# A chain of six layers on eight cores: activations turned in halves, mixing after the turn, a reordered attention, and gathered rows summed by accumulating transposes

## The edit

The same mathematics with another order and other operands, behind the first layer alone. (1) Every layer norm reads a copy of X in SBUF, and writes `ybuf` in two halves; in four of the five layers TensorE transposes the upper 16 bits of each half as bf16, and the low part separately. (2) In `mix` the activation is transposed in fp32, ScalarE copies it with a gap for the token before, and VectorE mixes the turned tensor, in place of 32 matmuls with shift matrices. (3) In the attentions q and k stay fp32, v is made behind the scores; the 16 matmuls of `four` move ahead of the second attention, the two `row` matmuls behind the turn of `mlp`. (4) ScalarE's sums of absolute values of `proj` 0 to 2 move ahead of the softmax of the first attention. (5) `win` runs qj, kj, qi, ki; three scaled copies of the gathered rows are written, and 12 fp32 transposes accumulate their sum in PSUM, once for each of two states.

```diff
@@ layer norm, VectorE
-                dve.tensor_scalar(ybuf[:], bank, mv[:, 0:1], nw[:, 1:2], ALU.subtract, ALU.mult).then_inc(y_ready, 1)
+                if nth:
+                    dve.wait_ge(x_copied, nth)
+                for half in range(2):
+                    sl = slice(2 * half * P, (2 * half + 2) * P)
+                    dve.tensor_scalar(ybuf[:, sl], X[:, sl], mv[:, 0:1], nw[:, 1:2], ALU.subtract, ALU.mult).then_inc(y_ready, 1)
@@ turn_y, TensorE
-                turned(bank, ybuf).then_inc(banks.ready(("y", name)), 1)
+                for half in range(2):
+                    bank = take(("y", name, half), False).bitcast(BF16)
+                    pe.wait_ge(y_ready, y_count(name, half))
+                    for k in (2 * half, 2 * half + 1):
+                        sl = slice(k * P, (k + 1) * P)
+                        ins = pe.transpose(bank[:, sl], high_part(ybuf)[:, sl], ident_high)
+                    ins.then_inc(banks.ready(("y", name, half)), 1)
@@ attention, TensorE
-                product(v_bank, (name, "v"), yT, waits, first=False).then_inc(banks.ready((name, "v")), 1)
...
-                            for i, (lq, lk) in enumerate(((0, 0), (0, 1), (1, 0))):
-                                ins = pe.matmul(bank[half, keys], qT[lq][f, m, t], kT[lk][f, m, t], start=n == 1 and i == 0,
...
+                            ins = pe.matmul(bank[half, keys], qf[f, m, t], kf[f, m, t], start=n == 1,
+                                            stop=n == 1 or m >= KC - 2 and b == NB - 1)
                     ins.then_inc(banks.ready(key), 1)
-                if n == 1:
-                    bank = take("four")
...
+                row(v_bank, 0, 2 * n + 1, True)
+                wait_loaded(pe, (name, "v"))
+                product(v_bank, (name, "v"), yT, waits, first=False).then_inc(banks.ready((name, "v")), 1)
@@ attention, ScalarE
-                keep_x(bank_of(("win", "out")) if n else psum[:, 7], name)
-                high(("y", name), yT[0])
...
+                keep_x(bank_of(("win", "out")) if n else psum[:, 7], (1, 3)[n])
+                high_y(name)
+                if n == 0:
+                    for i in range(3):
+                        abs_sum(1, i)
...
+                act.activation(warm[0:1], ident[0:1, 0:1], ACT.Exp)
+                for g in range(2):
+                    act.wait_ge(p_shifted, 2 * n + g + 1)
+                    act.activation(prob[:, g], prob[:, g], ACT.Exp, scale=AD ** -0.5).then_inc(p_exp, 1)
...
-                if n == 0:
-                    for i in range(2):
-                        abs_sum(1, i)
-                if n == 0:
-                    for i in range(2, 4):
-                        abs_sum(1, i)
@@ mix, VectorE
+            def mix(i, k):
+                return dve.scalar_tensor_tensor(out=mixed[i][:, k].rearrange("p (b s) -> p b s", b=NB), in0=step[:, k].rearrange("p (b s) -> p b s", b=NB),
+                                                scalar=col(("mu_k", "mu_r")[i], k), in1=moved[:, k, :, 0:S], op0=ALU.mult, op1=ALU.add)
+            for half in range(2):
+                dve.wait_ge(mix_moved, half + 1)
+                for k in (2 * half, 2 * half + 1):
+                    ins = dve.tensor_tensor(step[:, k].rearrange("p (b s) -> p b s", b=NB), moved[:, k, :, 1:S + 1], moved[:, k, :, 0:S], ALU.subtract)
+                c.link(ins)
+                mix(0, 2 * half)
+                mix(0, 2 * half + 1).then_inc(mix_high, 1)
@@ win, VectorE
+                for w in range(3):
+                    ins = dve.tensor_scalar(scaled_rows[w], win[:, w], expo[:, s, w:w + 1], None, ALU.mult)
+                ins.then_inc(comb_ready, 1)
...
+            lower_part(("win", "qj"), qjT)
             ternarise(1, 0)
...
+            products(0, "kj")
...
+            least_of(0)
+            lower_part(("win", "qi"), qiT)
+            rows_of_states(0)
+            ternarise(1, 1)
+            products(1, "ki")
+            least_of(1)
             lower_part(("comb", 0), combT[0])
+            rows_of_states(1)
             lower_part(("comb", 1), combT[1])
             ternarise(1, 2)
             ternarise(1, 3)
@@ win, TensorE
+            for s, x in enumerate(("vj", "vi")):
+                bank = take(("comb", s))
+                pe.wait_ge(comb_ready, s + 1)
+                for k in range(KC):
+                    for w in range(3):
+                        ins = pe.matmul(bank[:, k * P:(k + 1) * P], scaled_rows[w][:, k * P:(k + 1) * P], ident[:], is_transpose=True,
+                                        start=k + w == 0, stop=w == 2 and k == KC - 1)
+                ins.then_inc(banks.ready(("comb", s)), 1)
+                wait_loaded(pe, ("win", x))
+                ins = turned_product(cv_bank, ("win", x), combT[s], parts_of(("comb", s)), s)
```

More of the change, by code:

```diff
@@ L279, in build @@
         ones = sb("ones", [P, P])
-        shift = sb("shift", [P, P])
-        step = sb("step", [P, P])
+        y_low = sb("y_low", [P, D], BF16)
         causal = sb("causal", [P, S], BF16)
@@ L453, in build, with y_count, high_part @@
         LAYERS = ["z", "a0", "mix", "win", "a1", "mlp"]
+        LOW_LAYERS = ["a0", "win", "a1", "mlp"]
+        def y_count(name, half):
+            return 2 * LAYERS.index(name) + half
+        def high_part(x):
+            return x.bitcast(BF16).rearrange("p (n t) -> p n t", t=2)[:, :, 1]
         block = ctx.enter_context(nc.Block())
@@ L474, in turned_product @@
                     x = xT[1] if n == 1 else xT[0]
[L475 to L480, removed]
+                    if at == 1 and len(waits) == 3:
+                        waits[2]()
+                    for half in range(2):
+                        if n == 0:
+                            waits[0](half)
+                        elif half == 0:
+                            (waits[1], lambda: wait_low(pe, key))[n - 1]()
+                        for m in range(KC):
+                            sl = slice(m * P, (m + 1) * P)
+                            for k in (2 * half, 2 * half + 1):
+                                ins = pe.matmul(bank[:, sl], w[:, k, sl], x[:, k, :], start=not begun,
+                                                stop=at == 2 and half == 1 and m == KC - 1 and k == KC - 1 and part != 0)
+                                begun = True
                 return ins
@@ L630, in widen @@
                     else:
-                        ins = turned_product(bank, key, yT, (lambda: before.wait_high(pe, "z"), lambda: before.wait_freed(pe, "z")), order=(0, 1, 2))
+                        ins = turned_product(bank, key, yT, (lambda half: before.wait_high(pe, "z"), lambda: before.wait_freed(pe, "z")), order=(0, 1, 2))
                     ins.then_inc(bk.ready(key), 1)
@@ L650, in narrow @@
                         ins = product(psum[:, 7], key, (hid_high[:, quarter], hid_low[i]),
-                                      (lambda: None, lambda: pe.wait_ge(hid_low_ready, i)), first=False, last=False)
+                                      (lambda half: None, lambda: pe.wait_ge(hid_low_ready, i)), first=False, last=False)
                     else:
@@ L736, in attention @@
                             keys = slice(S * (NB * (m // 2) + b), S * (NB * (m // 2) + b) + S)
-                            for i, (lq, lk) in enumerate(((0, 0), (0, 1), (1, 0))):
-                                ins = pe.matmul(bank[half, keys], qT[lq][f, m, t], kT[lk][f, m, t], start=n == 1 and i == 0,
-                                                stop=i == 2 and (n == 1 or m >= KC - 2 and b == NB - 1))
+                            ins = pe.matmul(bank[half, keys], qf[f, m, t], kf[f, m, t], start=n == 1,
+                                            stop=n == 1 or m >= KC - 2 and b == NB - 1)
                     ins.then_inc(banks.ready(key), 1)
-                if n == 1:
-                    bank = take("four")
[L744 to L748, removed]
+                v_bank = take((name, "v"), False)
+                pe.wait_ge(rows_loaded, 16)
+                row(v_bank, 0, 2 * n + 1, True)
+                wait_loaded(pe, (name, "v"))
+                product(v_bank, (name, "v"), yT, waits, first=False).then_inc(banks.ready((name, "v")), 1)
                 sum_bank = take((name, "o"), False)
@@ L777, in _, with mixes @@
             attention("a0")
-            held.add(banks.at[("a0", "o")][0])
-            pe.wait_ge(mu_loaded, 16)
-            for i in range(2):
[L783 to L796, removed]
+            for half in range(2):
+                bank = take(("y", "mix", half), False)
+                pe.wait_ge(y_ready, y_count("mix", half))
+                for k in (2 * half, 2 * half + 1):
+                    ins = pe.transpose(bank[:, k * P:(k + 1) * P], ybuf[:, k * P:(k + 1) * P], ident[:])
+                ins.then_inc(banks.ready(("y", "mix", half)), 1)
+            def mixes(i):
```

(129 more changed lines are left out.)

208 lines of the change are left out of this document (94 added, 114 removed).

## What the kernel has to compute

```python
x = x + L0_xattn(layernorm(x), ctx, mask)        # 16 heads of 64 over 1601 keys, and a SiLU MLP
x = x + L0_attn(layernorm(x))                    # causal, 16 heads of 32   ("a0")
x = x + L0_ffn(layernorm(x))                     # "mix"
x = x + L1_xattn(layernorm(x), ctx, ids, ptrs)   # "win"
x = x + L1_attn(layernorm(x))                    # 16 heads of 32, no mask  ("a1")
x = x + L1_ffn(layernorm(x))                     # "mlp", ternary weights

# mix
x_prev = concat([zeros, x[:, :-1]])
xr = mu_r * x + (1 - mu_r) * x_prev;  xk = mu_k * x + (1 - mu_k) * x_prev
out = sigmoid(xr @ W_r.T) * (square(relu(xk @ W_k.T)) @ W_v.T)

# win: three rows of ctx per token, at ptr, ptr + 1, ptr + 2
sj = (h @ Wqj.T) . (win @ Wkj.T) / sqrt(512)     # [token, 3]; the first is replaced by a rule of the ids
aj = softmax(sj);  cj = sum_w aj[w] * (win[w] @ Wvj.T)
si, ai, ci likewise with Wqi, Wki, Wvi
out = (w0 * cj + w1 * ci) @ Wout.T * gain

# mlp: absmean(W) = sign(W) where |W| > mean|W| / 2, else 0
h = gelu(x @ absmean(W_fc).T);  h = layernorm(h) * ln_w + ln_b;  out = h @ absmean(W_proj).T
```

## Baseline

| | |
|---|---|
| device time, median of 3 | 260.44 us (260.12 to 260.48) |
| span of the profiled execution, slowest core | 276.9 us (cores 267.2 to 276.9) |
| mean granted TensorE clock, that core | 0.770 |
| busy: PE, DVE, ACT, POOL | 235.1, 141.1, 88.5, 128.0 us |
| the part behind the first layer | from 120.95 us to the end |
| DMA, 121 to 146 us | busy share 1.00, 271 GB/s |
| DMA, 146 to 156 us | busy share 0.90, 309 GB/s |
| DMA, 156 to 163 us | busy share 0.28, 107 GB/s |

### One profiled run, no edit

How to read it: one execution, slowest core, us unless ns; L and a number is a source line. 1 busy time by engine, 2 the same in 40 slices (tenths; PEclk the granted TensorE clock), 3 DMA queues, 4 the chain that set the end, 5 groups by cost and what they waited for, 6 DMA issues and landing times.

```text
span 276.9 us, 4292 instructions; the slowest of 8 cores (267.2 to 276.9 us)
## 1 busy us (share of the span) xinstructions
PE 235.1 (85%) x1702; PEld 156.8 (57%) x1702; DVE 141.1 (51%) x292; ACT 88.5 (32%) x126; POOL 128.0 (46%) x151
## 2 busy tenths in 40 slices
PE   7496399999999999978998899296279699987995
PEld 5495399999534443428655593192067295442451
DVE  1544534646475995540381514745885515433572
ACT  2114001203878644001316718209110113313330
POOL 8810016982397498059921727949923700000000
PEclk9889588888888888885866668668758778885788
DMA  3999999998849380399999707649800000000001
GB/s 99 330 267 222 352 338 318 335 354 278 296 135 321 150 302 6 89 347 285 210 276 337 250 0 237 218 135 331 271 26 1 0 2 2 0 2 0 0 2 38
DMA packets 9492, 49.58 MB, mean 179 GB/s; under 512 B 1560, under 2 KB 2586, under 8 KB 4091
## 3 DMA queue, kind: packets, MB, share of 16 engines
q1 hardware_dynamic: 9228, 48.47, 54.2%
q0 software_dynamic: 240, 0.79, 1.7%
HBM read 48.99 MB, written 0.26 MB: 178 GB/s over the span
## 4 chain that ended last, share of the span: by engine, by line
PE 68%; DVE 14%; DMA 9%; issue 3%; ACT 3%; SPq 2%; DVEq 0%
PE psum L479 17%; PE psum L490 12%; DMA scratch<-in_ctx_t 9%; PE psum L616 5%; PE psum L654 5%; PE psum L498 5%; PE psum L854 4%; PE psum L564 3%; PE psum L880 3%; PE psum L463 2%; PE psum L747 2%; DVE ybuf L1133 1%; DVE scratch L1464 1%; PE psum L770 1%; PE psum L791 1%
## 5 line engine op out<-in xcount | busy, mean ns | idle before, releaser
L1622 POOL TENSOR_TENSOR low<-ring 128x512 bf16<-128x512 f32 x80 | 83.7, 1078 | 81.2 <-DMA ring<-in_weights 62.5
L888 ACT ACTIVATE scratch<-psum 128x512 bf16<-128x512 f32 (+4 forms) x25 | 13.3, 545 | 58.7 <-PE psum L575 20.7
L479 PE MATMUL psum<-yT,ring 128*128 128x128 bf16 x320 | 26.1, 255 | 2.4 <-ACT yT L888 1.6
L479 PEld LDWEIGHTS psum<-yT,ring 128*128 128x128 bf16 x320 | 24.3, 117 | 3.9 <-issue 2.1
L498 PE MATMUL psum<-yTf,ring 128*128 128x128 f32 x192 | 25.8, 302 | 0.8 <-ACT yTf L888 0.8
L498 PEld LDWEIGHTS psum<-yTf,ring 128*128 128x128 f32 x192 | 25.3, 217 | 1.1 <-DMA ring<-in_weights 1.0
L1622 POOL TENSOR_TENSOR scratch<-ring 128x512 bf16<-128x512 f32 x16 | 19.2, 1226 | 5.4 <-DMA ring<-in_weights 5.4
L616 PE MATMUL psum<-scratch 100*128 100x512 f32 x32 | 19.2, 699 | 0.0
L490 PE MATMUL psum<-ring,scratch 128*128 128x512 bf16 x48 | 13.8, 433 | 3.8 <-DVE scratch L1346 2.1
L564 PE MATMUL psum<-win,scratch 128*100 128x128 f32 x64 | 9.8, 328 | 7.2 <-DMA scratch<-in_ctx_t 7.2
L463 PE MATMUL psum<-ident,ybuf 128*128 128x128 f32 x20 | 4.2, 350 | 12.9 <-DVE ybuf L1133 9.7
(11 more groups left out here) (226 smaller groups left out, 432.5 us busy)
## 6 DMA issues: line engine op xcount, KB each, us to landing
ring<-in_weights SPq DMA_DIRECT2D x36, 1024.0 KB, 8.6
scratch<-in_weights SPq DMA_DIRECT2D x6, 1024.0 KB, 14.2
scratch<-in_ctx SPq DMA_DIRECT2D x2, 800.0 KB
scratch<-in_ctx_t SPq DMA_DIRECT2D x2, 800.0 KB, 20.9
X<-in_x SPq DMA_DIRECT2D x1, 256.0 KB, 3.3
win<-in_gamma SPq DMA_DIRECT2D x1, 256.0 KB, 6.1
win<-in_wkv SPq DMA_DIRECT2D x1, 256.0 KB, 9.4
tokens<-ybuf SPq DMA_DIRECT2D x1, 256.0 KB, 2.0
```

The costliest lines, as they stand in the source:

```text
L479: ins = pe.matmul(bank[:, sl], w[:, k, sl], x[:, k, :], start=at + m + k == 0 and part != 1, stop=at == 2 and m == KC - 1 and k == KC - 1 ...
L888: return act.activation(dst, src, ACT.Copy)
L1622: ins = pool.tensor_tensor(low_of(unit)[:, k], whole(unit)[:, k], high_of(unit)[:, k], ALU.subtract)
```

## Measured

The kernel now needs 5.5% more time.

| | before | after |
|---|---|---|
| device time, median of 4 runs | 260.33 us | 274.77 us |
| ratio after / before | | 1.0547 (95% interval 1.0522 to 1.0571) |

The change makes the kernel 14.4 us slower; the forecast was 257.5 us.

A forecast was written before the change was run, and what follows sets the result against it. Behind the first layer, a single chain of TensorE alternating with layer-norm and softmax stretches was taken to bound the kernel. Terms: +8.7 - 11.2 = -2.5 us, leaning further for the clock: 257.5 us, between 251.5 and 262.0.

The forecast's parts named there:

- The stall in the first attention: First attention: sums wait for loads landing near 147.7 us; net about +8 us, plus 0.7 for TensorE's clock.
- 9.3 were forecast: First attention: the first exponential moves from 140.46 to about 149.8 us, 9.3 us later; about 1.2 come back.
- the 0.7 us allowed: First attention: a slower TensorE clock after the idle time costs +0.7 us.
- mix, forecast -3.8 us: Mix, from the write of ybuf to the first product: a shorter way, less a low-clock loss, gives -3.8 us.
- 7.7 us down to 2.5: Mix: the way from ybuf to the first product shrinks to half a write, two transposes, copies and mixing steps.
- less 1.4 for a product that starts at the low clock: Mix: 1.4 us of the gain is lost because the product starts at the low clock.
- win, forecast -4.6 us: From mix's first product to win's end: early kj and logits under qi gain, against ternary steps and transposes; -4.6 us.
- only 2.6 us of ternary steps and 24 transposes: Win: VectorE's ternary steps of about 2.6 us stand between, and 24 transposes come in, against the gains.
- The second attention, forecast -2.8 us: Second attention: matmuls of four fill the layer norm's wait and v fills the softmax's; -2.8 us.
- the earlier turn is used up by the row matmuls behind it: Mlp: the gain of the earlier turn is spent on the row matmuls behind it; 0 us.
- The forecast's strongest way to a slower kernel: First attention's stall costs 10 us, ternary steps hold back win, gains stay at 8: 262.5 us; slower had chance 0.20.

## Review

### Why the prediction was wrong

The main cause of the measured slowdown is the place of three sums of absolute values in ScalarE's program. They stand ahead of the first attention's softmax and wait for weights that are still on the way. Put into the kernel before, with nothing else changed, this alone took it from 260.2 to 272.7 us. Taken out of the changed kernel (the same sums over data already in SBUF), the first attention fell from 39.7 to 31.7 us and the kernel from 274.8 to 270.3. That return is smaller than the 12.4 us, in part since `mix` then grew by 1.3 us; the rest of the gap was not taken apart. The forecast had this stall in it. What it missed are gains that did not come, above all in `win`, and the loss in `mlp`.

- **The stall in the first attention, forecast +8.7 us, measured +9.3: right in its mechanism, and near in size in part by luck.** The exponentials waited as foreseen, because the DMA engines were full and the landing of the last load could be read from the trace of before. With the wait taken away 8.0 us came back, and 1.3 us stayed. The terms of the forecast were off: counted from the statistics of the layer norm, the exponential came 8.2 us later on the slowest core (25.4 and 17.2 us) and 10.3 us later in the median core, where 9.3 were forecast. The cold TensorE cost more than the 0.7 us allowed on the slowest core, where the output product alone took 5.3 us and not 2.8; on three of the eight cores it took at most 2.9.
- **mix, forecast -3.8 us, measured -0.4: the steps that failed are the way to the first product, "7.7 us down to 2.5", and "less 1.4 for a product that starts at the low clock".** The way from `ybuf` to the first product fell from 6.2 to 3.5 us, 2.7 and not 5.2: the 7.7 us that I began from belonged to a profile at clock 0.770, and the new way took 1.0 us more than summed. The product rose from 2.7 to 5.0 us, 2.3 us and not 1.4. Before, the clock rose from 0.50 to 1.00 while the 32 shift matmuls ran, and the product behind them ran at 1.00; without them it ran at 0.56 on average. The new addition to X in SBUF also took 1.5 us, where the one with an operand in PSUM had taken 0.7.
- **win, forecast -4.6 us, measured +2.4: the largest miss, 7.0 us.** The step that failed is that early `kj` and logits made under the `qi` product shorten the layer, with only 2.6 us of ternary steps and 24 transposes against them; no price stood there for the three scaled copies. One gain came: TensorE's waits for the gathered rows fell from 6.8 us to 3.3 on the slowest core. The 3.3 us are the three scalings, which took 3.6 us beside GpSimd's making of the low parts, and 1.3 us for the first state with GpSimd still. The ternary steps were mis-sized: the last two alone take 5.8 us, stand before the low part of the last activation, and now have only the `vi` product to hide under, where before they had the `vj` and the `vi` product. TensorE waits 2.3 us for that low part, and before it didn't wait there. And TensorE is busy 29.3 us in this stage on the slowest core, and was busy 27.2, in part as the second 12 transposes took 2.8 us at a granted clock of 0.50. These waits were read from the traces; no run took the ternary steps away, so how the 7.0 us divide is open.
- **The second attention, forecast -2.8 us, measured -3.0: right.** In the trace `four` (3.5 us) stands in the layer norm's wait and v behind the scores in the softmax's, as computed. No run put either back, so their shares are not shown.
- **mlp, forecast 0, measured +3.2: the step "the earlier turn is used up by the row matmuls behind it" was mis-sized.** The row matmuls took 3.3 us, at a granted clock of 0.56 and behind the turn, where before they ran in the layer norm's wait and cost nothing. With them put back ahead, this part fell from 11.8 to 8.7 us. It had been 8.6 us before the change, so the earlier turn gave nothing, and the row matmuls were a loss of their own.

The three scalings and the changed ternary order, seen in the changed kernel: VectorE's scalings of the two states, with the ternary steps at the end of `win`, from the chain of waits:

```profile
192.49 1.28 DVE scratch L1560 x3
...
199.98 3.59 DVE scratch L1560 x3
...
207.86 5.79 DVE ternary L1245 x2
```

and GpSimd beside the second:

```profile
199.88 4.58 POOL L1704 TENSOR_TENSOR low<-ring 128x512 bf16<-128x512 f32 x4
```

The accumulating transposes, the operation that stands out in the change, are neither the main cause nor a gain: with the rows summed on VectorE and plain transposes instead, `win` was 1.3 us shorter and the kernel took 275.8 us. When the waits of the absolute sums, the order of the row matmuls and the accumulating transposes were all taken back, it took 264.4 us, ratio 1.013 to before. What is left, about 4 us on the slowest core, lies in the first attention, mix and win; the slower VectorE operations beside GpSimd are seen there in the rows, but no run took them away, so their share is open.

The sum thus failed in its gains: 11.2 us were counted, 3.4 came (3.0 in the second attention, 0.4 in mix), and two stages lost 5.6 us. The forecast's strongest way to a slower kernel named the stall and the ternary steps, but still left 8 us of gains standing.

### What to carry to other kernels

An instruction that waits for a transfer holds up everything behind it in its engine's program: before moving work ahead to use an idle engine, look up when its operand lands, not only whether the engine is free. Cost moved work by where it now stands: two matmuls in a layer norm's wait were free, and the same ones behind it took 3.3 us. Before summing durations from a profile, compare its span with the device time; a profile at another clock overstates what matmuls cost and so what their removal gives. And work taken off TensorE just ahead of a product is partly repaid by that product's low clock: in `mix` 2.3 of 2.7 us.

### What the runs showed of the hardware

- VectorE operations whose operands all lie in SBUF are slower beside GpSimd's elementwise work. A 128x512 scaling of fp32 took 0.43 us on average with GpSimd still and 1.2 us beside it, a multiply-add of two tensors 0.75 and 1.41 us, the bf16 low part of `ybuf` 0.69 and 1.41 us, a 128x128 subtraction 0.25 and 1.03 us; those with an operand in PSUM stayed at 0.69 us. The Trainium skill, page "SBUF — State Buffer", section "SBUF: two separate sides", says that VectorE (in a two-port mode, or with two SBUF inputs against a GpSimd operation that reads SBUF) and GpSimd lock one port pair, and whichever starts first holds it for its whole instruction. The trace agrees: 0.7 to 0.8 us come on top of each operation, whether it takes 0.25 or 0.69 us alone, and not a share of its length. A GpSimd operation took 1.0 us.
- Fp32 transposes run at either clock: 12 of them took 1.50 us right behind a product, at a granted clock of 1.00 (2.4 GHz), and 2.79 us after 3.3 us of idle time, at 0.50 (1.2 GHz). Whether they raise the clock themselves is open. Behind these 12 at 0.50 the product of 48 matmuls ran at 1.00 on four cores of the changed kernel and began at 0.50 on the other four; behind 4 of them in their place (1.1 us, after 3.1 to 3.9 us of idle time, and not 2.8 to 3.3) it began at 0.50 on all eight cores. The Trainium skill, page "TensorE: Matmul & The Clock Gate", section "Part 4: PE-mode transpose", says that the full clock does not engage in transpose mode, and that transposes do not count as busy for the clock in the same way. On the first the trace differs (1.50 us at 1.00), and the measurement decides; on the second the cores are divided.
- Cores that came to the first attention early gained nothing from it under the stall: in the changed kernel they began between 110.6 and 116.8 us and all left it between 152.5 and 155.9, as the landing of the loads set the end.
